# A two-stage attention on running sums: products and factors kept in PSUM, the difference on GpSimd, and half a step of the order turned

## The chip, the cores and the metric

One Trainium2 chip, all 8 cores. Each core works on its own sequence of 4096 positions; nothing is exchanged between them. The time is that of the slowest core for one execution, in microseconds on the device.

## What is computed

The input has 8 sequences of 4096 positions with 1024 features. Three layers follow each other, each on the layer-normed result of the one before and added to it: a quantized gated FFN (counted half), the attention, the same FFN again (counted half). The change touches the attention alone:

```python
V = x
K = jnp.exp(_linear(x, Wk1, bk1))
K_cum = jnp.cumsum(K, axis=1) + 1e-06
S = jnp.cumsum(K * V, axis=1) / K_cum
Q = jax.nn.sigmoid(_linear(x, Wq1, bq1))
O_ar = S * Q
E = jnp.concatenate([zero, V[:, 1:, :] - O_ar[:, :-1, :]], axis=1)
qk2_in = jnp.concatenate([zero, x[:, :-1, :]], axis=1)
K2 = _ma_k_activation(_linear(qk2_in, Wk2, bk2))   # a sigmoid
S2 = jnp.cumsum(K2 * E, axis=1)
Q2 = _ma_q_activation(Q)
Q2 = jnp.concatenate([zero, Q2[:, :-1, :]], axis=1)
O_ma = S2 * Q2
return _linear(O_ar + O_ma, Wproj, bproj)
```

There is no softmax over pairs: all sums run along the positions, so a feature is one partition and the positions lie along the free dimension.

## The kernel before, in words

Each engine has its own program, written out by hand: `tensor_program`, `vector_program`, `scalar_program`, `gpsimd_program` and `sync_program` (for the DMA issues). An engine works off its program strictly in order. They meet only in named semaphores: `T.wait_ge(s_k, s)` holds TensorE until ScalarE has counted `s_k` for step s. A wait is put on the instruction behind it; where several stand in a row, all but the last are instructions of their own on VectorE and ScalarE, and all are on the others.

The attention is cut into 8 chunks c of 512 positions and 8 blocks dc of 128 features, 64 steps s = 8c + dc. All tiles of a step are 128 x 512 f32. A step s does, by engine:

- TensorE (loop at L1020): `project` (L968) three times, wi = 0 keys into bank s % 2, wi = 1 queries into bank 2 + s % 2, wi = 2 second keys into bank 4 + s % 2, 8 matmuls each; before a bank is written again (two steps later) it waits for the ScalarE instruction that read it. Then from step 9 on one unit of `out_proj` (L989, 9 matmuls into bank 7) for the chunk before, eight units a chunk (`attn_units`, L725). In steps with dc >= 4 (called turning steps here) two `turn`s (L959) for the next chunk, each 4 transposes of 128 x 128 into bank 6. The other steps are called plain.
- ScalarE (L1879): `recip` (L1842) of step s - 1, which turns the key sum into its inverse by Ln and Exp with a table load ahead; `evac_k` (L1798, Exp from bank to the SBUF tile KB_), `evac_q` (L1809, a table load and Tanh into TQ), `evac_k2` (L1821, Tanh into the SBUF tile K2), `out_copy` (L1832) of bank 7, and then either `norm` (L1773) in plain steps or the copies of the two turns (L1780: each turned block is copied twice out of bank 6, to VB as the value and to XNT as matmul input). Bank 6 is single: the second turn waits for both copies of the first.
- VectorE (L1603): `sums` (L1482) of step s, the product key x value (KV) and two running sums over KB_ and KV in place, and `mix` (L1507) of step s - 1 in seven parts: 0 division, 1 first output OA, 2 the difference EB = V - OA shifted by one position, 3 times the second factor, 4 its running sum, 5 and 6 the second output, which lands in OB for the output projection. They are interleaved so that few instructions wait for the one before.
- GpSimd (L1966): seven copies of one column each, which carry the last value of a sum, or the column shifted by one, to the next chunk or step (kcc, kvc, s2c, oac, tqc and the first columns of OA and TQ), and in every second step the DMA issue that adds the output to x1s.

A running sum needs the last column of the same block one chunk earlier, 8 steps back, so sums of neighbouring steps don't depend on each other.

The second FFN (L906, f = 1) begins in the same banks once the attention is through; its first gates and ups wait for semaphores of steps 62 and 63.

Of the kernel before, what the change touches and what calls it, by code (L numbers as in the profile page):

```python
# [211 lines left out]
def emit(nc, st, L, counts):  # L212
# [47 lines left out]
    g_oa0, g_oac, g_s2c = sig("g_oa0"), sig("g_oac"), sig("g_s2c")  # L260
# [103 lines left out]
    def bank(b):  # L364
        return ps[:, b, :]
# [371 lines left out]
    def tensor_program():  # L737
# [65 lines left out]
        def gate_up(f, c, p):  # L803
# [5 lines left out]
            if f == 0 and c == 1 and p < 2:  # L809
                T.wait_ge(v_h, (0, 0, ORDER0[12 + p]))  # L810
            elif n >= 2:
                T.wait_ge(v_gate, (f, (n - 2) // NP, (n - 2) % NP))
            elif f == 1:
                T.wait_ge(s_k, NA * 8 - 2 + n)
# [10 lines left out]
            elif n >= 2:  # L825
                T.wait_ge(v_h, (f, (n - 2) // NP, (n - 2) % NP))
            elif f == 1:
                T.wait_ge(s_q, NA * 8 - 2 + n)
# [29 lines left out]
        def seven(c, b):  # L858
# [5 lines left out]
            if b == 0:  # L864
                if c > 0:
                    T.wait_ge(v_evac, (1, c - 1, "22"))
                else:
                    T.wait_ge(s_k2, NA * 8 - 1)
# [99 lines left out]
        def project(c, dc, wi):  # L968
# [3 lines left out]
            if s >= 2:  # L972
                T.wait_ge((s_k, s_q, s_k2)[wi], s - 2)
# [15 lines left out]
        def out_proj(c, u, b):  # L989
# [3 lines left out]
            elif u == 1:  # L993
                T.wait_ge(s_k2, NA * 8 - 2)
            elif u == 2:
                T.wait_ge(s_k2, NA * 8 - 1)
# [40 lines left out]
    def vector_program():  # L1037
# [444 lines left out]
        def sums(s, part):  # L1482
            c, dc = divmod(s, 8)
            r = s % 3
            if part == 0:
                V.wait_ge(s_k, s)
                V.wait_ge(s_vb, s)
                if s >= 3:
                    V.wait_ge(v_mix, (s - 3, "oa"))
                    V.wait_ge(g_kvc, s - 3)  # L1490
                else:
                    V.wait_ge(t_down, (0, NC - 1, 1, 3 + r))
                V.then_inc(ve.tensor_tensor(out=KV[r][:, :], in0=KB_[r][:, :], in1=VB[s % 12][:, :], op=ALU.mult),
                           v_kv, s)
            if part == 1:
                if c > 0:
                    V.wait_ge(g_kcc, s - 8)
                V.then_inc(ve.tensor_tensor_scan(out=KB_[r][:, :], data0=KB_[r][:, :], data1=KB_[r][:, :],
                                                 initial=kcc[:, dc:dc + 1], op0=ALU.add, op1=ALU.bypass), v_scank, s)
            if part == 2:  # L1500
                V.wait_ge(v_kv, s)
                if c > 0:
                    V.wait_ge(g_kvc, s - 8)
                V.then_inc(ve.tensor_tensor_scan(out=KV[r][:, :], data0=KV[r][:, :], data1=KV[r][:, :],
                                                 initial=kvc[:, dc:dc + 1], op0=ALU.add, op1=ALU.bypass), v_scankv, s)

        def mix(s, part):  # L1507
            c, dc = divmod(s, 8)
            r, e, vi = s % 3, s % 2, s % 12
            if part == 0:  # L1510
                V.wait_ge(s_rec, s)
                V.wait_ge(v_scankv, s)
                V.wait_ge(g_kvc, s)
                V.then_inc(ve.tensor_tensor(out=KV[r][:, :], in0=KV[r][:, :], in1=KB_[r][:, :], op=ALU.mult),
                           v_mix, (s, "s"))
            if part == 1:
                V.wait_ge(v_mix, (s, "s"))
                V.wait_ge(s_q, s)
                if s < 3:
                    V.wait_ge(s_round, (0, NC - 1, NP - 1))  # L1520
                    V.wait_ge(v_tq, (0, NC - 1, NP - 1))
                V.then_inc(ve.scalar_tensor_tensor(out=OA[r][:, 1:AT + 1], in0=TQ[r][:, 1:AT + 1], scalar=1.0,
                                                   in1=KV[r][:, :], op0=ALU.add, op1=ALU.mult), v_mix, (s, "oa"))
            if part == 2:
                V.wait_ge(v_mix, (s, "oa"))
                V.wait_ge(g_oa0, s)
                if s < 2:
                    V.wait_ge(t_down, (0, NC - 1, 1, NP - 1))
                V.then_inc(ve.tensor_tensor(out=EB[e][:, :], in0=VB[vi][:, :], in1=OA[r][:, 0:AT], op=ALU.subtract),
                           v_mix, (s, "sub" if c == 0 else "e"))  # L1530
                if c == 0:
                    V.wait_ge(v_mix, (s, "sub"))
                    V.then_inc(ve.memset(EB[e][:, 0:1], 0.0), v_mix, (s, "e"))
            if part == 3:
                V.wait_ge(v_mix, (s, "e"))
                V.wait_ge(s_k2, s)
                V.then_inc(ve.scalar_tensor_tensor(out=K2[r][:, :], in0=K2[r][:, :], scalar=1.0, in1=EB[e][:, :],
                                                   op0=ALU.add, op1=ALU.mult), v_mix, (s, "k2"))
            if part == 4:
                V.wait_ge(v_mix, (s, "k2"))  # L1540
# [520 lines left out]
```

## Time and profile before

| what | us |
|---|---|
| time, median of 3 runs (lowest, highest) | 3518.06 (3517.75, 3633.11) |
| the profiled execution's own time | 3518.55 |
| span of its slowest core, core 7 | 3517.5 |
| TensorE busy over the span | 3235.6 (92%) |
| VectorE busy | 2609.2 (74%) |
| ScalarE busy | 1820.2 (52%) |
| GpSimd busy | 711.9 (20%) |
| first to last projection matmul of the attention | 1575.3 to 2154.7 |

The profile is one execution, taken by the hardware profiler. Busy is the time in which an engine had an instruction under way; shares are of the span. PE is TensorE's matmul, PEld its weight load, DVE VectorE, ACT ScalarE, POOL GpSimd. In timeline rows the first number is the start in us from the span's start, the second the duration; what stands in brackets at the end is the idle time of the engine before and what ended it. The end of a VectorE or ScalarE instruction overlaps with the start of the next, so the time that it costs its engine is the distance between two starts.

### The profile page before, as it was taken

How to read it: one execution, taken by the hardware profiler on the slowest of the kernel's cores; microseconds unless marked ns; L12 is line 12 of the kernel's file. 1: busy time of each engine (PE TensorE's matmuls, PEld its weight loads, DVE VectorE, ACT ScalarE, POOL GpSimd, SP SyncE). 2: the span in 40 equal slices, each digit the busy share in tenths (PEclk: the TensorE clock that was granted, in tenths of full speed). 3: DMA queues.
4: the chain of work that ended last, by engine and by line, in shares of the span. 5: the costliest groups of instructions: out<-in, count | busy, mean ns of one | idle time of the engine just before them, and what ended most of it. 6: DMA issues, size and time to landing. Idle time of an engine off the chain costs nothing.

```text
span 3517.5 us, 62648 instructions; the slowest of 8 cores (3504.2 to 3517.5 us)
## 1 busy us (share of the span) xinstructions
PE 3235.6 (92%) x23318; PEld 2274.0 (65%) x23318; DVE 2609.2 (74%) x4705; ACT 1820.2 (52%) x2551; POOL 711.9 (20%) x1222
## 2 busy tenths in 40 slices
PE   1567999999999999998988898999999999999999
PEld 1444777777777777763434344877777777777775
DVE  4855777777777767658998997777777777777775
ACT  6773444444444444447888885444444444444442
POOL 0000000000000000003454443233333333333331
PEclk9888999999999999999999999999999999999999
DMA  7775311111111111180222324344444444444443
GB/s 251 270 226 175 138 43 43 43 44 43 51 46 43 42 37 37 49 150 31 52 55 52 77 42 120 92 125 127 129 129 127 124 133 135 125 125 125 137 125 133
DMA packets 112122, 356.38 MB, mean 101 GB/s; under 512 B 14033, under 2 KB 36561, under 8 KB 103122
## 3 DMA queue, kind: packets, MB, share of 16 engines
q1 hardware_dynamic: 98898, 327.22, 28.6%
q0 software_dynamic: 12928, 25.17, 4.6%
q8 instruction: 192, 3.15, 0.4%
q14 instruction: 104, 0.85, 0.1%
HBM read 290.47 MB, written 70.25 MB: 103 GB/s over the span
## 4 chain that ended last, share of the span: by engine, by line
PE 74%; DVE 11%; ACT 7%; issue 4%; DMA 3%; SPq 0%; POOL 0%; DVEq 0%; ACTq 0%; POOLq 0%
PE ps L832 22%; PE ps L818 21%; PE ps L853 12%; PE ps L887 9%; PE ps L985 5%; PE ps L1005 2%; DVE hring L1282 1%; DMA half<-wdt 1%; PE ps L902 1%; ACT L1846 1%; DMA stg<-wgt 1%; PE ps L964 1%; DVE tq L1325 1%; DVE stg L1074 1%; DVE pp L1256 1%
## 5 line engine op out<-in xcount | busy, mean ns | idle before, releaser
L818 PE MATMUL ps<-aq,wg 128*128 128x256 bf16 x7936 | 956.1, 274 | 20.8 <-DVE pp L1256 10.8
L832 PE MATMUL ps<-aq,wu 128*128 128x256 bf16 x7936 | 948.9, 273 | 11.4 <-DVE hring L1282 11.4
L818 PEld LDWEIGHTS ps<-aq,wg 128*128 128x128 fp8e4 x7936 | 777.2, 98 | 190.9 <-issue 32.7
L832 PEld LDWEIGHTS ps<-aq,wu 128*128 128x128 fp8e4 x7936 | 776.1, 98 | 106.8 <-issue 15.9
L1747 ACT ACTIVATE pp<-pp 128x512 f32<-128x512 f32 x496 | 312.4, 630 | 911.9 <-DVE pp L1256 910.5
L1256 DVE TENSOR_TENSOR pp<-ps,cgb 128x512 f32<-128x512 f32 x496 | 340.4, 686 | 428.6 <-PE ps L818 426.9
L853 PE MATMUL ps<-wd,hring 128*128 128x512 fp8e4 x2048 | 482.6, 383 | 34.5 <-ACT wd L1654 19.9
L1282 DVE TENSOR_TENSOR hring<-ps,pp 128x512 f32<-128x512 f32 x496 | 341.1, 688 | 151.9 <-PE ps L832 98.9
L1756 ACT ACTIVATE pp<-hring 128x512 f32<-128x512 f32 x496 | 313.3, 632 | 266.4 <-DVE hring L1282 266.4
L887 PE MATMUL ps<-wdf,hring 128*128 128x512 fp8e4 x1680 | 403.9, 381 | 0.0
L1752 ACT CAST hring<-tq 128x512 bf16<-128x512 int32 x512 | 312.5, 620 | 170.3 <-DVE tq L1325 169.0
L1325 DVE TENSOR_TENSOR tq<-hring,s2b 128x512 int32<-128x512 f32 x512 | 350.4, 725 | 10.3 <-ACT hring L1752 9.4
L853 PEld LDWEIGHTS ps<-wd,hring 128*128 128x128 bf16 x2048 | 200.6, 99 | 240.5 <-issue 45.7
L1243 DVE TENSOR_TENSOR mx<-mx,pp 128x512 f32<-128x512 f32 x465 | 327.6, 704 | 25.1 <-ACT pp L1756 24.6
L1932 POOL TENSOR_TENSOR hring<-hring 128x256 bf16<-128x256 bf16 x240 | 163.6, 682 | 806.7 <-ACT hring L1752 806.7
L1909 POOL DMA_DIRECT2D wgb<-wk1t x2 | 2.0, 1014 | 1495.6 <-PE ps L818 1495.6
L985 PE MATMUL ps<-xnt,wgb 128*128 128x512 bf16 x1024 | 252.0, 390 | 10.0 <-ACT xnt L1796 8.8
L887 PEld LDWEIGHTS ps<-wdf,hring 128*128 128x128 bf16 x1680 | 164.5, 98 | 149.0 <-issue 2.8
L985 PEld LDWEIGHTS ps<-xnt,wgb 128*128 128x128 bf16 x1024 | 101.9, 100 | 134.1 <-issue 21.9
L1937 POOL TENSOR_TENSOR hring<-hring 128x256 bf16<-128x256 bf16 x240 | 182.3, 760 | 0.1
L985 PE MATMUL ps<-xnt,wub 128*128 128x512 bf16 x512 | 122.9, 381 | 0.0
L1005 PE MATMUL ps<-wub,ob 128*128 128x512 bf16 x512 | 121.6, 380 | 0.0
(165 smaller groups left out, 3319.4 us busy)
## 6 DMA issues: line engine op xcount, KB each, us to landing
wdf<-wdf SPq DMA_DIRECT2D x120, 512.0 KB, 3.7
wdf<-wdf SPq DMA_DIRECT2D x120, 384.0 KB, 3.4
stg<-wut SPq DMA_DIRECT2D x21, 1024.0 KB, 12.6
stg<-wgt SPq DMA_DIRECT2D x16, 1024.0 KB, 17.5
xp<-x SPq DMA_DIRECT2D x32, 512.0 KB, 4.2
stg<-wdt SPq DMA_DIRECT2D x16, 1024.0 KB, 14.0
xr<-x SPq DMA_DIRECT2D x32, 512.0 KB, 4.4
x1s<-xr SPq DMA_DIRECT2D x32, 512.0 KB, 2.7
```

Of the source, the lines that this page charges most:

```text
L818: mm = te.matmul(out=ps[:, k, t2 * CT:(t2 + 1) * CT], lhsT=cols(WG, ic, i0), rhs=aq[c % 2][:, ic, :], start=(ic == 0), stop=(ic == 7))
L832: mm = te.matmul(out=ps[:, 2 + k, t2 * CT:(t2 + 1) * CT], lhsT=cols(WU, ic, i0), rhs=aq[c % 2][:, ic, :], start=(ic == 0), stop=(ic == 7))
L853: mm = te.matmul(out=bank(b + hf), lhsT=hq[sl][:, i2, t2 * 128:(t2 + 1) * 128], rhs=WD[:, 2 * pr + i2, hf * 512:(hf + 1) * 512], start=(pr ...
L887: mm = te.matmul(out=bank(bk), lhsT=a, rhs=W[:, o + w:o + w + 512], start=(one == 1 and pr == 0), stop=(pr == NP - 1), skip_group_check=(o ...
L985: mm = te.matmul(out=bank(2 * wi + b), lhsT=w[dc // 4][:, kc, dc % 4 * 128:dc % 4 * 128 + 128], rhs=XNT[c % 2][:, kc, off:off + AT], start ...
L1243: V.then_inc(ve.tensor_tensor(out=m[:, :, :], in0=m[:, :, :], in1=pp[b][:, :, :], op=ALU.max), v_max, (f, c, p))
L1256: V.then_inc(ve.tensor_tensor(out=pp[b][:, :, :], in0=two(bank(k)), in1=cgb[c % 2][:, :].unsqueeze(1).to_broadcast([128, 2, CT]), op=ALU.m ...
L1282: V.then_inc(ve.tensor_tensor(out=hs[f][sl][:, :, :], in0=two(bank(2 + k)), in1=pp[b][:, :, :], op=ALU.mult), v_h, (f, c, p))
L1325: V.then_inc(ve.tensor_tensor(out=tq[j % 2][:, :, :], in0=hs[f][sl][:, :, :], in1=s2b[c % 2][:, :].unsqueeze(1).to_broadcast([128, 2, CT]) ...
L1747: S.then_inc(se.activation(out=pp[n % 3][:, :, :], in_=pp[n % 3][:, :, :], func=AF.Silu), s_silu, (f, c, p))
L1752: S.then_inc(se.copy(out=hq[q][:, :, :] if f == 0 else two(hf[q][:, 0:512]), in_=tq[j % 2][:, :, :]), s_round, (f, c - 1, j))
L1756: S.then_inc(se.activation(out=pp[n % 3][:, :, :], in_=hs[f][ring(f, c, p)][:, :, :], func=AF.Abs), s_habs, (f, c, p))
```

## The change

Nothing of what is computed changes. Four things do:

- ScalarE writes the key, the second factor and the inverse of the key sum back into the PSUM banks that the projections came from. VectorE's products (key x value, the division, the second factor, the second output's first product) go to PSUM banks too, and the running sums read from there and write the SBUF tiles KB_, KV, K2. Their second input, which has no effect, is a broadcast one in place of the tile itself. The projections then wait for VectorE (`v_mix`, `v_scankv`) where they waited for ScalarE.
- The difference V - OA moves from VectorE (`mix` part 2) to GpSimd, ahead of the copies of its step.
- VectorE's order: key x value and its sum come one step later (for s - 1 in step s), the second output two steps later (s - 2); only the key sum is of step s itself.
- TensorE's order: turn, output projection, second keys of s, the other turn, keys and queries of s + 1. ScalarE copies the first turn between `evac_k` and `evac_q`.

```diff
@@ tensor_program, project
             if s >= 2:
-                T.wait_ge((s_k, s_q, s_k2)[wi], s - 2)
+                if wi == 0:
+                    T.wait_ge(v_mix, (s - 2, "oa"))
+                elif wi == 1:
+                    T.wait_ge(v_scankv, s - 2)
+                else:
+                    T.wait_ge(v_mix, (s - 2, "ob"))
@@ tensor_program, the loop over steps
-            if c < NA:
-                for wi in range(3):
-                    if s >= 2 or wi == 2:
-                        project(c, dc, wi)
+            turning = c + 1 < NA and dc >= 4
+            if turning:
+                turn(c + 1, 2 * (dc - 4))
             if s in units:
                 out_proj(*units[s], 7)
-            if c < NA and c + 1 < NA and dc >= 4:
-                turn(c + 1, 2 * (dc - 4))
+            if c < NA:
+                project(c, dc, 2)
+            if turning:
                 turn(c + 1, 2 * (dc - 4) + 1)
+            if 0 < s < NA * 8 - 1:
+                project((s + 1) // 8, (s + 1) % 8, 0)
+                project((s + 1) // 8, (s + 1) % 8, 1)
@@ vector_program, in place of sums and mix
+        def key_value(s):
+            V.wait_ge(s_k, s)
+            V.wait_ge(s_q, s)
+            V.wait_ge(s_vb, s)
+            V.then_inc(ve.tensor_tensor(out=bank(2 + b), in0=bank(b), in1=VB[s % 12][:, :], op=ALU.mult), v_kv, s)
+            V.wait_ge(v_kv, s)
...
+            V.then_inc(ve.tensor_tensor_scan(out=KV[r][:, :], data0=bank(2 + b), data1=ones[:, 0, 0:1].to_broadcast([128, AT]),
+                                             initial=kvc[:, dc:dc + 1], op0=ALU.add, op1=ALU.bypass), v_scankv, s)
+        def key_sum(s):
...
+            V.then_inc(ve.tensor_tensor_scan(out=KB_[r][:, :], data0=bank(b), data1=ones[:, 0, 0:1].to_broadcast([128, AT]),
+                                             initial=kcc[:, dc:dc + 1], op0=ALU.add, op1=ALU.bypass), v_scank, s)
+        def first_out(s):
+            V.wait_ge(s_rec, s)
+            V.wait_ge(v_scankv, s)
+            V.then_inc(ve.tensor_tensor(out=bank(b), in0=KV[r][:, :], in1=bank(b), op=ALU.mult), v_mix, (s, "s"))
+            V.wait_ge(v_mix, (s, "s"))
...
+            V.then_inc(ve.scalar_tensor_tensor(out=OA[r][:, 1:AT + 1], in0=TQ[r][:, 1:AT + 1], scalar=1.0,
+                                               in1=bank(b), op0=ALU.add, op1=ALU.mult), v_mix, (s, "oa"))
+        def second_sum(s):
+            V.wait_ge(s_k2, s)
+            V.wait_ge(g_e, (s, "e"))
+            V.then_inc(ve.scalar_tensor_tensor(out=bank(4 + b), in0=bank(4 + b), scalar=1.0, in1=EB[e][:, :],
+                                               op0=ALU.add, op1=ALU.mult), v_mix, (s, "k2"))
...
+            V.then_inc(ve.tensor_tensor_scan(out=K2[r][:, :], data0=bank(4 + b), data1=ones[:, 0, 0:1].to_broadcast([128, AT]),
+                                             initial=s2c[:, dc:dc + 1], op0=ALU.add, op1=ALU.bypass), v_scan2, s)
+        def second_out(s):
+            V.wait_ge(v_scan2, s)
+            V.wait_ge(g_tq0, s)
+            V.then_inc(ve.scalar_tensor_tensor(out=bank(4 + b), in0=TQ[r][:, 0:AT], scalar=1.0, in1=K2[r][:, :],
+                                               op0=ALU.add, op1=ALU.mult), v_mix, (s, "q2"))
...
+            V.then_inc(ve.scalar_tensor_tensor(out=OB[c % 2][:, dc, :], in0=bank(4 + b), scalar=K2SCALE / 4.0,
+                                               in1=OA[r][:, 1:AT + 1], op0=ALU.mult, op1=ALU.add),
+                       v_mix, (s, "ob"))
@@ vector_program, the loop over steps
+            if s > 0:
+                key_value(s - 1)
             if s == 1:
                 evac(0, NC - 1, 1)
+            if s > 1:
+                second_out(s - 2)
             if s > 0:
+                first_out(s - 1)
...
+            if live:
+                key_sum(s)
+            if s > 0:
+                second_sum(s - 1)
+            if s == NA * 8:
+                second_out(s - 1)
@@ scalar_program
-            S.then_inc(se.activation(out=KB_[r][:, :], in_=bank(b), func=AF.Exp, bias=bsb[:, 8 + dc:9 + dc]), s_k, s)
+            S.then_inc(se.activation(out=bank(b), in_=bank(b), func=AF.Exp, bias=bsb[:, 8 + dc:9 + dc]), s_k, s)
...
-            S.then_inc(se.activation(out=K2[r][:, :], in_=bank(4 + b), func=AF.Tanh, scale=0.5 * K2SCALE,
+            S.then_inc(se.activation(out=bank(4 + b), in_=bank(4 + b), func=AF.Tanh, scale=0.5 * K2SCALE,
...
+            S.wait_ge(v_kv, s)
+            S.then_inc(se.activation(out=bank(s % 2), in_=KB_[r][:, :], func=AF.Exp, scale=-1.0), s_rec, s)
...
                 evac_k(s)
+                if c + 1 < NA and dc >= 4:
+                    turn(c + 1, 2 * (dc - 4))
                 evac_q(s)
@@ gpsimd_program, the loop over steps
+            if s > 0:
+                q = s - 1
+                qd, qr = q % 8, q % 3
...
+                G.then_inc(ge.tensor_copy(out=OA[qr][:, 0:1], in_=oac[:, qd:qd + 1]), g_oa0, q)
+                G.wait_ge(v_scankv, q)
+                G.then_inc(ge.tensor_copy(out=kvc[:, qd:qd + 1], in_=KV[qr][:, AT - 1:AT]), g_kvc, q)
+                G.wait_ge(v_mix, (q, "oa"))
+                G.wait_ge(g_oa0, q)
...
+                G.then_inc(ge.tensor_tensor(out=EB[q % 2][:, :], in0=VB[q % 12][:, :], in1=OA[qr][:, 0:AT],
+                                            op=ALU.subtract), g_e, (q, "sub" if q < 8 else "e"))
...
+                G.then_inc(ge.tensor_copy(out=oac[:, qd:qd + 1], in_=OA[qr][:, AT:AT + 1]), g_oac, q)
```

In the second FFN the waits of the first two gates and ups, of `seven` and of `out_proj` on `s_k`, `s_q` and `s_k2` become waits on the same VectorE semaphores.

## Rows read from the trace of the kernel before

**Rows 1.** Busy time by window (window: us, PE, PEld, DVE, ACT, POOL, PEclk, DMA share, GB/s).

```profile
1800.00:1900.00 100.00, 92.46 (x427) 40.90 (x426) 91.75 (x114) 89.97 (x118) 47.76 (x86) 1.00 0.28 66
```

**Rows 2.** Timeline of VectorE, plain step s = 35 (start, us, engine, line, op).

```profile
1898.05 0.69 DVE L1514 TENSOR_TENSOR kv<-kv,kb 128x512 f32<-128x512 f32 x1
...
1899.86 1.28 DVE L1498 TENSOR_TENSOR_SCAN kb<-kb,sm 128x512 f32<-128x512 f32 x1
1901.05 0.67 DVE L1529 TENSOR_TENSOR eb<-vb,oa 128x512 f32<-128x512 f32 x1
1901.82 0.69 DVE L1537 SCALAR_TENSOR_TENSOR kk<-kk,eb 128x512 f32<-128x512 f32 x1
...
1904.99 0.69 DVE L1548 SCALAR_TENSOR_TENSOR eb<-tqa,kk 128x512 f32<-128x512 f32 x1
1905.72 0.69 DVE L1556 SCALAR_TENSOR_TENSOR ob<-eb,oa 128x512 bf16<-128x512 f32 x1
1906.33 0.68 DVE L1514 TENSOR_TENSOR kv<-kv,kb 128x512 f32<-128x512 f32 x1
```

**Rows 3.** Timeline of PE from a turn in s = 29 to a turn in s = 30.

```profile
1845.46 0.60 PE L964 MATMUL ps<-ident,xt 128*128 128x128 f32 x4
1847.43 0.63 PE L964 MATMUL ps<-ident,xt 128*128 128x128 f32 x4 [1.37 <-ACT xnt L1796]
...
1847.89 1.91 PE L985 MATMUL ps<-xnt,wgb 128*128 128x512 bf16 x8
...
1855.28 0.60 PE L964 MATMUL ps<-ident,xt 128*128 128x128 f32 x4
```

**Rows 4.** Timeline of ScalarE, turning step s = 31.

```profile
1858.94 1.28 ACT L1846 ACT_TABLE_LOAD   x1
...
1864.10 0.68 ACT L1829 ACTIVATE kk<-ps,sm 128x512 f32<-128x512 f32 x1
...
1865.29 0.59 ACT L1840 COPY out<-ps 128x512 f32<-128x512 f32 x1 [0.50 <-PE ps L1005]
...
1867.66 0.59 ACT L1788 COPY vb<-ps 128x512 f32<-128x512 f32 x1 [0.81 <-PE ps L964]
...
1868.76 1.28 ACT L1846 ACT_TABLE_LOAD   x1
```

**Rows 5.** Timeline of VectorE: the key-value product of steps 29, 37 and 45.

```profile
1844.17 0.68 DVE L1493 TENSOR_TENSOR kv<-kb,vb 128x512 f32<-128x512 f32 x1
...
1915.20 0.68 DVE L1493 TENSOR_TENSOR kv<-kb,vb 128x512 f32<-128x512 f32 x1
...
1987.92 0.68 DVE L1493 TENSOR_TENSOR kv<-kb,vb 128x512 f32<-128x512 f32 x1
```

**Rows 6.** Timeline of PE behind the second turn of s = 36.

```profile
1909.27 3.43 PE L985 MATMUL ps<-xnt,wgb 128*128 128x512 bf16 x8
```

**Rows 7.** Timeline of VectorE and GpSimd where one hands over to the other.

```profile
1856.67 1.28 DVE L1504 TENSOR_TENSOR_SCAN kv<-kv,sm 128x512 f32<-128x512 f32 x1
...
1857.87 1.26 DVE L1543 TENSOR_TENSOR_SCAN kk<-kk,sm 128x512 f32<-128x512 f32 x1
1858.08 1.02 POOL L1998 COPY sm<-kv 128x1 f32<-128x1 f32 x1 [1.96 <-DVE kv L1504]
...
1874.96 0.18 POOL L1990 COPY oa<-sm 128x1 f32<-128x1 f32 x1
...
1875.18 0.69 DVE L1529 TENSOR_TENSOR eb<-vb,oa 128x512 f32<-128x512 f32 x1 [0.48 <-POOL oa L1990]
```

**Rows 8.** One line's instructions: GpSimd, L1932 (duration ns min/median/max, first and last start).

```profile
L1932 POOL TENSOR_TENSOR hring<-hring x240: 657/668/1116, 2260.1 to 3443.8; 128x256 bf16<-128x256 bf16 x120
```

**Rows 9.** Timeline of VectorE in the second FFN.

```profile
2401.26 0.69 DVE L1256 TENSOR_TENSOR pp<-ps,cgb 128x512 f32<-128x512 f32 x1 [0.86 <-PE ps L818]
2401.87 0.68 DVE L1243 TENSOR_TENSOR mx<-mx,pp 128x512 f32<-128x512 f32 x1
```

**Rows 10.** Groups by line, VectorE, 1560 to 1960 us (busy us, mean ns | idle before).

```profile
L1334 DVE SCALAR_TENSOR_TENSOR xr<-ps,sm,xr 128x512 f32<-128x512 f32 x6 | 4.2, 745 | 7.4 <-PE ps L853 7.4
```

More of the change, by code:

```diff
@@ L1480, in ffn @@
                                                        op0=ALU.mult, op1=ALU.add), v_evac, (1, NC - 1, t2, hf_))
-        def sums(s, part):
+        def key_value(s):
             c, dc = divmod(s, 8)
[L1484 to L1505, printed above, removed]
@@ new lines, in key_value @@
+            r, b = s % 3, s % 2
+            V.wait_ge(s_k, s)
[3 more added lines that the diff above has]
+            V.wait_ge(v_kv, s)
+            if c > 0:
+                V.wait_ge(g_kvc, s - 8)
+            if s >= 3:
+                V.wait_ge(g_kvc, s - 3)
+            else:
+                V.wait_ge(t_down, (0, NC - 1, 1, 3 + r))
+            V.then_inc(ve.tensor_tensor_scan(out=KV[r][:, :], data0=bank(2 + b), data1=ones[:, 0, 0:1].to_broadcast([128, AT]),
+                                             initial=kvc[:, dc:dc + 1], op0=ALU.add, op1=ALU.bypass), v_scankv, s)
@@ new lines, in key_sum @@
+        def key_sum(s):
+            c, dc = divmod(s, 8)
+            r, b = s % 3, s % 2
+            V.wait_ge(s_k, s)
+            if c > 0:
+                V.wait_ge(g_kcc, s - 8)
+            if s < 3:
+                V.wait_ge(t_down, (0, NC - 1, 1, r))
+            V.then_inc(ve.tensor_tensor_scan(out=KB_[r][:, :], data0=bank(b), data1=ones[:, 0, 0:1].to_broadcast([128, AT]),
+                                             initial=kcc[:, dc:dc + 1], op0=ALU.add, op1=ALU.bypass), v_scank, s)
@@ L1606, in vector_program @@
             if s > 0:
-                mix(s - 1, 0)
-            if live:
-                sums(s, 0)
-            if s > 0:
-                mix(s - 1, 1)
-            if live:
-                sums(s, 1)
+                key_value(s - 1)
             if s == 1:
                 evac(0, NC - 1, 1)
+            if s > 1:
+                second_out(s - 2)
             if s > 0:
-                mix(s - 1, 2)
+                first_out(s - 1)
             if s == 1:
@@ L1621, in vector_program @@
                 row_factors(NC - 1, 1)
+            if live:
+                key_sum(s)
             if s > 0:
-                mix(s - 1, 3)
-            if live:
-                sums(s, 2)
-            if s > 0:
-                mix(s - 1, 4)
-                mix(s - 1, 5)
-                mix(s - 1, 6)
+                second_sum(s - 1)
+            if s == NA * 8:
+                second_out(s - 1)
             if s >= NA * 8 - 8:
@@ L1968, in gpsimd_program @@
             r = s % 3
+            if s > 0:
+                q = s - 1
+                qd, qr = q % 8, q % 3
+                if q >= 3:
+                    G.wait_ge(v_mix, (q - 3, "ob"))
+                else:
+                    G.wait_ge(s_round, (0, NC - 1, NP - 1))
+                    G.wait_ge(v_tq, (0, NC - 1, NP - 1))
+                if q >= 8:
+                    G.wait_ge(g_oac, q - 8)
+                if q >= 3:
+                    G.wait_ge(g_e, (q - 3, "e"))
+                G.then_inc(ge.tensor_copy(out=OA[qr][:, 0:1], in_=oac[:, qd:qd + 1]), g_oa0, q)
[3 more added lines that the diff above has]
+                G.wait_ge(g_oa0, q)
+                if q >= 2:
+                    G.wait_ge(v_mix, (q - 2, "k2"))
+                else:
+                    G.wait_ge(t_down, (0, NC - 1, 1, NP - 1))
+                G.then_inc(ge.tensor_tensor(out=EB[q % 2][:, :], in0=VB[q % 12][:, :], in1=OA[qr][:, 0:AT],
+                                            op=ALU.subtract), g_e, (q, "sub" if q < 8 else "e"))
+                if q < 8:
+                    G.wait_ge(g_e, (q, "sub"))
+                    G.then_inc(ge.memset(EB[q % 2][:, 0:1], 0.0), g_e, (q, "e"))
+                G.then_inc(ge.tensor_copy(out=oac[:, qd:qd + 1], in_=OA[qr][:, AT:AT + 1]), g_oac, q)
             if c < NA:
```

114 lines of the change are left out of this document (29 added, 85 removed).

## The prediction

> **What bounds the kernel now.** The change touches only the attention stage, so I first look for its place: in the table above the projection matmuls run from 1575 to 2155 us, 64 steps (chunk c of 512 positions, column block dc; s = 8c + dc). The two FFN stages around it are left alone, so whatever happens, the time moves by what 64 steps give. The second view is the busy time by window. In 100 us in the middle of the stage PE is busy 92.5, VectorE 91.7 and ScalarE 90.0 us [rows 1]: three engines are almost full, and no single one explains the time. So each kind of step has to be read by itself, in the timeline.
>
> Plain steps (dc 0 to 3): VectorE goes from one `mix` part 0 to the next in 1906.33 - 1898.05 = 8.28 us without a gap [rows 2]. Ten instructions fill it: three running sums and seven plain ones. The rows also give the pace: a plain instruction followed by an independent one holds the engine 0.61 us (1905.72 to 1906.33), with one wait for its own result 0.73 (1904.99 to 1905.72), with two waits 0.77 (1901.05 to 1901.82, a little shorter instruction, so 0.79 for one of 0.69), and a running sum 1.19 to 1.20 (1899.86 to 1901.05). PE needs less: from the K projection at 1847.89 to the turn at 1855.28, 7.39 us [rows 3].
>
> Turning steps (dc 4 to 7, with 2 x 4 transposes): the period is 1855.28 - 1845.46 = 9.82 us [rows 3], though VectorE could do 8.28. PE transposes block A, waits 1.37 us until ScalarE has copied bank 6, transposes block B [rows 3]. ScalarE in turn waits 0.50 us for the output projection and 0.81 us for block B; without those, its 9.82 us (1858.94 to 1868.76) would be 8.5 [rows 4]. PE without its wait: 9.82 - 1.37 = 8.45. So here the hand-over PE - ScalarE - PE on one bank is the bound, not an engine.
>
> A chunk of eight steps takes 71.03 or, every second time, 72.69 us [rows 5], mean 71.9; 4 x 8.28 + 4 x 9.8 = 72.3 agrees. In the longer ones a projection of 8 matmuls took 3.43 us in place of 1.91 [rows 6], TensorE at its lower clock of 1.2 GHz, after a wait in a turn.
>
> **The change part by part.** *Plain steps, VectorE.* The subtraction leaves it, and nine instructions remain. They now stand in four dependent pairs, which costs back part of what is saved. From the diff's order, with the gaps above: key-value product 0.79 (waits for its own result and a GpSimd copy), its running sum 1.20, second output's two products 0.73 + 0.61, first output's two products 0.79 + x, where x holds the key sum and ends when the second-factor product may start, then this product 0.79 and its running sum 1.20. Without GpSimd x would be 0.61 + 1.20 = 1.81. But that product needs the subtraction, and this starts only when `first_out` ends: 0.69 (the instruction), 0.13 until GpSimd starts (the kv sum ended at 1857.95, the copy began at 1858.08), the subtraction itself, and 0.04 back to VectorE (1875.14 to 1875.18) [rows 7]. Its price isn't in the trace. The nearest row is GpSimd's two-input operation on 256 bf16 elements, 668 ns; a one-element copy takes 0.18 us, so (0.668 - 0.18)/256 = 1.9 ns an element, and 512 make 0.97 + 0.18 = 1.15 us [rows 7, 8]. Ends: 0.67 (length costs nothing), and 2.12 (an f32 element costs twice a bf16 one). I take 1.15, the slope of the nearest row. Then x = 0.69 + 0.13 + 1.15 + 0.04 = 2.01, 0.20 of it waiting, and the step is 0.79 + 1.20 + 0.73 + 0.61 + 0.79 + 2.01 + 0.79 + 1.20 = 8.12 us: 0.16 less than before, not 0.61.
>
> *PSUM in place of SBUF.* Reading PSUM costs VectorE nothing in one place: the gate product from a bank takes 0.69 us and the next instruction starts 0.61 us later [rows 9]. In another an SBUF-PSUM product has a mean of 745 ns against 690 [rows 2, 10], so 0.055 more. Writing PSUM from VectorE or ScalarE isn't in the trace. Ends: 0 and 0.055 for each of nine instructions, 0.5 us a step; below nothing too, as a result in PSUM could come back sooner (I allow 0.05 for each of four pairs). I take 0, the row that has the same kind of plain product. ScalarE's three writes to PSUM I price at nothing, between -0.05 and +0.05 each: in plain steps ScalarE has room, in turning ones this moves its 8.5 us by 0.15 at most. The running sums get a broadcast one as second input; they stay 1.28 long.
>
> *Turning steps.* PE's order becomes turn A, output projection, K2 projection, turn B, K and Q of the next step. Between A and B lie now 17 of the 33 matmuls of the 7.39 us, 3.8 us, in which ScalarE copies A (1.10 us for both copies, 1867.66 to 1868.76 [rows 4]). PE's 1.37 and ScalarE's 1.31 us of waiting go, and what is late next is PE and ScalarE themselves: 8.45 and 8.5, ahead of VectorE's 8.12. I take 8.5. Past what are the moved things taken? K(s+1) now waits for `first_out` of s-1 (bank still in use) and K2(s) for `second_out` of s-2; behind each stand all later matmuls on PE, and behind those ScalarE. Counted from the start of the key-value product, `second_out` ends at 3.4 us and `first_out` at 4.8 us of an 8.12 us step; the four groups of matmuls take 7.39 us in all, so PE catches up 0.7 us a step and the waits cost nothing. ScalarE's second exponential must wait for the key-value product (it overwrites the key), done 0.7 us into the step, and is needed at 3.3 us; under 0.7 long, it fits. GpSimd: seven copies of 0.2 to 1.0 us, one DMA issue of 0.85 in two steps and the subtraction are under 6 us of 8.12. The key-value copy stands ahead of the subtraction in its queue but is done before `first_out` is. SP issues nothing new.
>
> *Chunk ends.* After the last turn B the K projection of the next chunk needs its copy. ScalarE does second factor 0.69, output copy 0.6 and the two copies 1.10 first, 2.4 us from the end of K2, while PE has 0.46 us of transposes: 1.9 us of waiting for each of seven chunk ends, to be paid in full since nothing there has more slack. 0.4 us for falling into step again.
>
> *Sum.* A chunk 1 to 6: 4 x 8.12 + 4 x 8.5 + 1.9 + 0.4 = 68.8 against 71.9, so 6 x -3.1 = -18.6. Chunks 0 and 7 have VectorE as bound in all steps (no output projection beside the turns, or no turns): 16 x -0.16 = -2.6. Start and tail: the pipeline is half a step deeper, +1. Together -20 us on the profiled execution's 3518.5 (span 3517.5): 3498. The median of the runs shown is 3518.1, the same within 0.5.
>
> In short form, with p for VectorE's step where it is the bound everywhere: 64p - 560.5 is what the time moves by (48 steps in six chunks against 6 x 71.9, less 6 x 0.4 for the ends, 16 against 8.28, +1). It is 0 at p = 8.76.
>
> **The rivals.**
> *Slower: the subtraction comes late.* The key sum starts 0.08 us before `first_out` ends, so it is under way when GpSimd wants to read. A one-element copy that began beside a running sum took 1.02 us in place of 0.18 and ended with it [rows 7]: GpSimd's access waits for the sum to end. If so here, the subtraction runs from 0.61 + 1.28 on: x = 1.89 + 0.13 + 1.15 + 0.04 = 3.21, p = 9.32, 64 x 0.56 = +36, 3555 us. If only its price is 2.12: p = 9.09, +21, 3540. With both, p = 10.29, +98, 3617. It decides from a subtraction that ends 0.64 us later than I take it. Against it: the sum that blocked had two SBUF inputs, the new one has one in PSUM. The Trainium skill, "SBUF — State Buffer", section Who interferes with whom, says that a VectorE instruction with at most one SBUF input (outside its two-port modes) leaves GpSimd's port alone. By the row read plainly the result is 3555, by that rule 3498.
>
> *PSUM costs.* 0.055 for each of nine instructions: p = 8.62, in turning steps too; 64p - 560.5 = -9: 3510. The Trainium skill, "VectorE: DVE Perf Modes", section The TRN2 errata, gives a fixed 120 cycles with a PSUM source and 58 without; as an estimate 0.065 us each, which would make it 3518. For it: the 745 ns; against: the 0.61 gap.
>
> *It doesn't do what it says.* The wait between A and B only moves, to K2 behind `second_out` or to bank 6, and turning steps stay at 9.8: only 40 plain steps gain 0.16, 3513. For it: three engines at 90% leave no room for an irregular step; against: the slacks above.
>
> *Faster.* The subtraction is done within 0.95 us and pairs cost 0.73: p = 7.74 in plain steps; turning 8.35. A chunk is 4 x 7.74 + 4 x 8.35 + 2.3 = 66.7, so 6 x -5.2 - 16 x 0.54 + 1 = -39: 3480. For it: a larger fixed part than 0.18 us would make the slope smaller; against: the subtraction has to come under 0.95 us.
>
> **How the numbers follow.** Forecast 0.47, subtraction late 0.20 (0.04 of it both causes), PSUM costs 0.12, only moved 0.06, faster 0.15. The range runs from 3474 (the faster case and a little) to 3545, which takes in the price end 2.12 and leaves out the blocked cases and the tail below, near 0.2. The forecast's own range is 3485 to 3510. 2% (70 us) is about what a measurement of this kernel can tell from no change. For a gain of that size the stage would need p under 7.7 with no chunk ends, VectorE's own 7.74 being the least: 0.03. Slower by more needs both causes: 0.05. The rest, 0.92, lies within.
>
> **What would show it.** Right: plain steps of about 8.1 us with VectorE waiting 0.2 us for GpSimd ahead of the second-factor product; turning steps 8.4 to 8.6 with no wait between transposes; a wait of PE near 1.9 us at chunk ends; subtraction about 1.15 us, copies back to 0.2 us except beside the one product with two SBUF inputs. Wrong: a subtraction that ends with the key sum plus its own length; plain products over 0.7 us; a period of 9.8 left; or a longer first FFN or second FFN, which I take as untouched.

## The result and the profile after

The changed kernel took 3502.55 us (median of five runs, 3500.26 to 3504.90) against 3518.06; the ratio is 0.9956, 95% interval 0.9940 to 0.9972. The forecast of 3498 missed by 4.5 us; the direction was right. The profiled execution has a span of 3502.2 us on core 5. Executions in which the cores of a die ran at a lower granted clock are left out of the ratios, of the times of the kernel before in the next section and of experiment 7's time; of experiment 2 only one was left, so it has no ratio. The steps come out as follows.

| | forecast | before | after |
|---|---|---|---|
| plain step | 8.12 | 8.28 | 8.29 |
| turning step | 8.5 | 9.4 to 9.8 (mean of a chunk's four) | 8.29 |
| chunk 1 to 6, mean | 68.8 | 71.7 | 68.5 |
| loss at a chunk end (chunk less 8 steps) | 2.3 | | 0.7 to 2.7, mean 2.2 |
| last eight steps of the stage, change | -1.3 | | +5.7 |

The chunks are counted from the first output of s = 7 to that of s = 55. The 71.9 of the prediction was the mean of two chunks.

Busy time by window, which answers to [rows 1] (the same columns): PE is 1.7 fuller, VectorE 3.4 and GpSimd 11.6 us emptier.

```profile
1800.00:1900.00 100.00, 94.17 (x434) 41.44 (x433) 88.37 (x104) 89.96 (x118) 36.18 (x100) 1.00 0.30 59
```

A whole step of VectorE in its timeline, a turning one, against [rows 2]:

```profile
1857.54 0.67 DVE L1497 TENSOR_TENSOR ps<-ps,vb 128x512 f32<-128x512 f32 x1
1858.31 1.28 DVE L1505 TENSOR_TENSOR_SCAN kv<-ps,sm,ones 128x512 f32<-128x512 f32 x1
1859.51 0.68 DVE L1559 SCALAR_TENSOR_TENSOR ps<-tqa,kk 128x512 f32<-128x512 f32 x1
1860.22 0.69 DVE L1566 SCALAR_TENSOR_TENSOR ob<-ps,oa 128x512 bf16<-128x512 f32 x1
1860.83 0.68 DVE L1525 TENSOR_TENSOR ps<-kv,ps 128x512 f32<-128x512 f32 x1
1861.62 0.69 DVE L1532 SCALAR_TENSOR_TENSOR oa<-tqa,ps 128x512 f32<-128x512 f32 x1
1862.22 1.28 DVE L1517 TENSOR_TENSOR_SCAN kb<-ps,sm,ones 128x512 f32<-128x512 f32 x1
1863.81 0.70 DVE L1541 SCALAR_TENSOR_TENSOR ps<-ps,eb 128x512 f32<-128x512 f32 x1 [0.31 <-POOL eb L1988]
1864.62 1.28 DVE L1550 TENSOR_TENSOR_SCAN kk<-ps,sm,ones 128x512 f32<-128x512 f32 x1
1865.82 0.67 DVE L1497 TENSOR_TENSOR ps<-ps,vb 128x512 f32<-128x512 f32 x1
```

From 1857.54 to 1865.82 are 8.28 us, the gaps are within 0.02 of those of the prediction (0.77, 1.20, 0.71, 0.61, 0.79, x, 0.81, 1.20) but for x, which is 1863.81 - 1861.62 = 2.19 in place of 2.01. GpSimd's timeline in the same step, and one copy of the next, against [rows 7], says why:

```profile
1862.52 1.26 POOL L1988 TENSOR_TENSOR eb<-vb,oa 128x512 f32<-128x512 f32 x1 [2.30 <-DVE oa L1532]
...
1868.01 0.50 POOL L1981 COPY sm<-kv 128x1 f32<-128x1 f32 x1 [1.63 <-DVE kv L1505]
```

The subtraction takes 1.26 us (all 64 between 1.259 and 1.279) where 1.15 was taken, and starts 0.21 after the end of the first output (1861.62 + 0.69 = 1862.31) where 0.13 was. So the whole plain gain of 0.16 is gone.

ScalarE's timeline over a turning step, against [rows 4]:

```profile
1856.91 1.28 ACT L1842 ACT_TABLE_LOAD   x1
...
1863.10 0.65 ACT L1825 ACTIVATE ps<-ps,sm 128x512 f32<-128x512 f32 x1
1863.67 0.60 ACT L1836 COPY out<-ps 128x512 f32<-128x512 f32 x1
...
1865.25 1.28 ACT L1842 ACT_TABLE_LOAD   x1
```

No row in it has a wait: 8.34 us without a gap, where the prediction had 8.5. Two chunk ends in PE's timeline, the second with VectorE's beside it:

```profile
1862.80 0.60 PE L964 MATMUL ps<-ident,xt 128*128 128x128 f32 x4
1865.38 1.91 PE L990 MATMUL ps<-xnt,wgb 128*128 128x512 bf16 x8 [1.98 <-ACT xnt L1800]
...
1930.19 0.60 PE L964 MATMUL ps<-ident,xt 128*128 128x128 f32 x4
1933.04 3.55 PE L990 MATMUL ps<-xnt,wgb 128*128 128x512 bf16 x8 [2.25 <-ACT xnt L1800]
...
1947.43 0.70 DVE L1525 TENSOR_TENSOR ps<-kv,ps 128x512 f32<-128x512 f32 x1 [2.57 <-ACT ps L1846]
```

The first K projection of the next chunk waits 1.98 or 2.25 us (1.9 forecast); over the seven chunk ends it is 1.98 to 2.27, and 2.68 at the first. Behind the first wait shown it ran at 2.4 GHz (1.91 us) and VectorE's step became 8.99; behind the second at 1.2 GHz (3.55), and the step became 10.94. Of the seven chunk ends four are of the second kind, wholly or in part, the last among them. At the first one the step of 10.95 comes one later, behind a wait of PE of 3.00 us for VectorE's output.

### The profile page after: what moved, and what is told of

It is laid out like the page before. It is cut to its first block, busy times and chain, and to the rows that moved or that the text cites. A ratio compares the mean times of both kernels' runs of the same rounds, so it can differ in the third digit from the quotient of the medians.

```text
span 3502.2 us, 62681 instructions; the slowest of 8 cores (3486.3 to 3502.2 us)
## 1 busy us (share of the span) xinstructions
PE 3241.3 (93%) x23318; PEld 2273.9 (65%) x23318; DVE 2578.2 (74%) x4633; ACT 1814.1 (52%) x2551; POOL 638.8 (18%) x1294
## 4 chain that ended last, share of the span: by engine, by line
PE 70%; DVE 14%; issue 7%; ACT 4%; DMA 3%; POOL 2%; SPq 0%; DVEq 0%; POOLq 0%; ACTq 0%
PE ps L832 22%; PE ps L818 21%; PE ps L853 12%; PE ps L887 9%; POOL eb L1988 2%; PE ps L990 2%; DVE ps L1525 1%; DMA half<-wdt 1%; DVE hring L1290 1%; DVE ps L1559 1%; DVE ps L1497 1%; DVE oa L1532 1%; DVE ps L1541 1%; PE ps L1010 1%; PE ps L902 1%
```

## Experiments

Each edit is against the changed kernel unless it says otherwise. Experiments 1 to 4, 5 to 8 and 9 and 10 ran on three chips. The kernel before, run beside them, had medians of 3519.4, 3519.3 and 3518.9 there, with single executions from 3516.5 to 3524; the changed version that ran on two of the chips (experiment 8) differs by 1.8 us. Steps and chunks of an experiment are read on the slowest core, unless it says otherwise.

**1. The turn's split alone**, in the kernel before:

```diff
@@ tensor_program (K projection, then turn A, then the rest)
+                    if wi == 0 and c + 1 < NA and dc >= 4:
+                        turn(c + 1, 2 * (dc - 4))
...
-                turn(c + 1, 2 * (dc - 4))
@@ scalar_program: the same turn moved between evac_k and evac_q
```

> The kernel before, with one thing of the change alone: the first turn of a turning step moved behind the K projection on TensorE, and its copies between evac_k and evac_q on ScalarE. Everything stays in SBUF, the difference stays on VectorE. Theory A (the gain of the change is the split of the two turns): the 24 turning steps that have an output projection beside them fall from 9.5 to 9.8 us to 8.3 to 8.6, no PE wait of 1.3 us between the transposes is left, and the time is 3488 to 3500 us, as good as the whole change or better. Theory B (the gain is the work taken from VectorE and the PSUM banks; the wait in a turn only moves): within 5 us of 3518.

Measured: 3492.87 us, ratio 0.9930 (0.9914 to 0.9945). PE's timeline:

```profile
1838.57 0.60 PE L964 MATMUL ps<-ident,xt 128*128 128x128 f32 x4
1839.01 1.91 PE L985 MATMUL ps<-xnt,wgb 128*128 128x512 bf16 x8
1840.75 0.62 PE L964 MATMUL ps<-ident,xt 128*128 128x128 f32 x4
```

One projection between the two transposes is enough. Turning steps take 8.39 to 8.52 (once 8.86), plain ones 8.27 to 8.40, a chunk 67.4 to 67.7. PE still waits for ScalarE's copies in two places of a chunk, 1.66 us in the first turning step and 1.57 ahead of the next chunk's K projection, but VectorE's step at a chunk end is 8.46, so that costs almost nothing. This part alone gives more than the whole change; the other parts together cost 9.7 us on top of it.

**2. The turns adjacent again**, behind the K2 projection, and ScalarE's copies of both at the end of its step, with everything else changed:

```diff
-            if turning:
-                turn(c + 1, 2 * (dc - 4))
...
             if turning:
+                turn(c + 1, 2 * (dc - 4))
                 turn(c + 1, 2 * (dc - 4) + 1)
```

> The changed kernel with the two turns of a step together again, behind the K2 projection on TensorE and at the end of the step on ScalarE. All else of the change is kept. Theory A: turning steps go back to 9.4 us or more, 24 x 1.2 = 29 us are lost, 3525 to 3535. Theory B: the turns are hidden anyway, 3500 to 3508.

Measured: 3543.37 us, one execution. PE's timeline:

```profile
1871.24 0.60 PE L964 MATMUL ps<-ident,xt 128*128 128x128 f32 x4
1873.74 0.63 PE L964 MATMUL ps<-ident,xt 128*128 128x128 f32 x4 [1.90 <-ACT xnt L1799]
```

The wait between the transposes is back, at 1.90 us (1.37 before, [rows 3]); turning steps take 10.34 (three of four), a chunk 75.1. By this one execution the split is worth 41 us in the changed kernel. The direction is theory A's, its size was too small.

**3. The difference back on VectorE**, between key sum and second-factor product:

```diff
+            V.then_inc(ve.tensor_tensor(out=EB[e][:, :], in0=VB[s % 12][:, :], in1=OA[r][:, 0:AT],
+                                        op=ALU.subtract), v_mix, (s, "sub" if c == 0 else "e"))
-                G.then_inc(ge.tensor_tensor(out=EB[q % 2][:, :], in0=VB[q % 12][:, :], in1=OA[qr][:, 0:AT],
-                                            op=ALU.subtract), g_e, (q, "sub" if q < 8 else "e"))
```

> The changed kernel with the difference back on VectorE, between the key sum and the second-factor product, and all of the rest kept. From the start of the first output to the start of the second-factor product the changed kernel takes 2.20 us (it waits for GpSimd); here it is 0.60 + 1.20 + 0.77 = 2.57. Theory A (GpSimd's part gives back most of what it takes over): a step of 8.66 us in place of 8.29, 60 x 0.37 = +22, 3520 to 3528. Theory B (all of the 0.61 us of the instruction are worth their time): +37 and more, 3538 or over. Theory C (the step is bound by PE or ScalarE, VectorE's 8.29 is by chance): 3502 to 3508.

Measured: 3524.13, ratio 1.0015 (1.0004 to 1.0026), as theory A had it. VectorE's timeline, the division in two steps:

```profile
1878.50 0.69 DVE L1525 TENSOR_TENSOR ps<-kv,ps 128x512 f32<-128x512 f32 x1
...
1887.15 0.69 DVE L1525 TENSOR_TENSOR ps<-kv,ps 128x512 f32<-128x512 f32 x1
```

The step is 8.66 us (8.65 here), 0.37 longer: 64 x 0.37 = 24 against 21.6 measured. GpSimd's subtraction, though VectorE waits 0.31 us for it, is worth these 21.6 us within the new order. Without it the new order is 0.38 longer than the old one's 8.28, with it they are level.

**4. The key sum with two SBUF inputs**, the rival's lock made on purpose (the sum then adds ones in place of the keys):

```diff
-            V.then_inc(ve.tensor_tensor_scan(out=KB_[r][:, :], data0=bank(b), data1=ones[:, 0, 0:1].to_broadcast([128, AT]),
+            V.then_inc(ve.tensor_tensor_scan(out=KB_[r][:, :], data0=ones[:, 0, 0:1].to_broadcast([128, AT]), data1=ones[:, 0, 0:1].to_broadcast([128, AT]),
```

> The changed kernel, but the key sum reads both its inputs from SBUF (a broadcast one twice) in place of one from PSUM: it sums ones, not keys, so that part of the computation is left out. Instructions and waits are as many as before. Lock theory (a VectorE instruction with two SBUF inputs holds up GpSimd's reads, one with a PSUM input doesn't): the difference, issued while the key sum is under way, ends only 1.3 us after it, from first output to second-factor product 3.3 us in place of 2.20, a step of 9.4 us, 60 x 1.1 = +66, 3560 to 3575, and the difference shows about 2.3 us long or starts 1 us later. Other theory (GpSimd and VectorE share nothing that matters here): 3502 within 5, the difference 1.27 us long.

Measured: 3543.59, ratio 1.0072 (1.0056 to 1.0088). VectorE's timeline, then GpSimd's:

```profile
1875.28 1.28 DVE L1517 TENSOR_TENSOR_SCAN kb<-ones,sm 128x512 f32<-128x512 f32 x1
1877.65 0.70 DVE L1541 SCALAR_TENSOR_TENSOR ps<-ps,eb 128x512 f32<-128x512 f32 x1 [1.10 <-POOL eb L1988]
```

```profile
1875.57 2.05 POOL L1988 TENSOR_TENSOR eb<-vb,oa 128x512 f32<-128x512 f32 x1 [2.29 <-DVE oa L1532]
```

The running sum is as long as before, 1.28, but the subtraction beside it takes 2.05 in place of 1.26 and ends 1.06 us after the sum (1877.62 against 1876.56). The step is 9.07, the time 41 us more. So the lock is real, it hangs on the sum's inputs, and the changed kernel escapes it since its sum reads a bank. Only its size was too large in the theory: 1.06 follows the sum, not 1.27, and 3543.59 lies below the 3560 to 3575 expected.

**5. The key-value product where VectorE waits.** The product of s goes between key sum of s and second-factor product of s - 1; its running sum stays behind:

```diff
             if s > 0:
-                key_value(s - 1)
+                value_sum(s - 1)
...
                 key_sum(s)
+                key_value(s)
```

> The changed kernel, with the key-value product of step s (the product alone, not its sum) moved forward on VectorE to stand between the key sum of s and the second-factor product of s - 1. It then covers the wait for GpSimd's difference (0.39 us: 2.20 from first output to second-factor product against 0.60 + 1.20) and no longer waits for its own sum behind it (0.79 becomes 0.60). Theory A (these two gaps are where the 0.61 us that VectorE was relieved of went): VectorE's step is 7.7 us, plain steps fall from 8.29 to 7.7 to 7.9, turning ones to 8.2 to 8.3 where ScalarE and PE are the bound; 32 + 16 steps by 0.45 give 3480 to 3490. Rival (PE and ScalarE are just behind VectorE in all steps): 3497 to 3503.

Measured: 3491.01, ratio 0.9915 (0.9893 to 0.9938), 11.5 us under the changed kernel and 1 above the range of theory A. VectorE's timeline, two divisions and, one step on, the product:

```profile
1892.80 0.69 DVE L1530 TENSOR_TENSOR ps<-kv,ps 128x512 f32<-128x512 f32 x1
...
1900.45 0.69 DVE L1530 TENSOR_TENSOR ps<-kv,ps 128x512 f32<-128x512 f32 x1
...
1903.68 0.70 DVE L1497 TENSOR_TENSOR ps<-ps,vb 128x512 f32<-128x512 f32 x1 [0.56 <-ACT tqa L1824]
```

The wait of 0.31 goes, and the product no longer stands straight ahead of its own sum; what each of the two is worth wasn't measured apart. A plain step that nothing else holds up takes 7.66, a turning one 8.33 to 8.34, with VectorE now waiting for ScalarE. At a chunk end two steps take 9.6 and 9.45, and a chunk 67.75 (one of them 66.1).

**6. The last transposition of a chunk early**, ahead of the K2 projection, and ScalarE's copies of it ahead of its copy of K2:

```diff
+            if turning and dc == 7:
+                turn(c + 1, 7)
             if c < NA:
                 project(c, dc, 2)
-            if turning:
+            if turning and dc < 7:
                 turn(c + 1, 2 * (dc - 4) + 1)
```

> The changed kernel, with the last turn of a chunk (dc = 7) ahead of the K2 projection on TensorE and its copies ahead of evac_k2 on ScalarE, so that the next chunk's K projection finds them done. If the chunk ends cost what they do since PE waits some 2 us for these copies (and, in five of seven, since it then runs a projection at the lower clock): steps of 10.95 us go, chunk ends cost 0.7 at most, 5 x 2 + 2 x 0.3 = 10 us less, 3490 to 3495. If the output projection ahead of K2 is the cause: 3500 to 3504.

Measured: 3502.45, ratio 0.9951 (0.9934 to 0.9968), no gain: the 3490 to 3495 expected of the wait for the copies was missed. Two chunk starts in PE's timeline:

```profile
1877.42 0.37 PE L1008 MATMUL ps<-bp,on 3*128 3x512 bf16 x1 [2.30 <-DVE ob L1568]
1877.73 3.38 PE L1010 MATMUL ps<-wub,ob 128*128 128x512 bf16 x8
...
1946.48 0.37 PE L1008 MATMUL ps<-bp,on 3*128 3x512 bf16 x1 [2.02 <-DVE ob L1568]
1946.78 1.90 PE L1010 MATMUL ps<-wub,ob 128*128 128x512 bf16 x8
```

The wait for ScalarE's copy is down to 0.6 us, and PE runs ahead of VectorE. One step later it stands at the first output projection of the finished chunk, which needs VectorE's last output: a wait of 2.0 to 2.4 us (3.0 the first time) took the old one's place, and in three of seven cases half the clock behind it. The step costs 9.35 or, in three of chunks 1 to 6, 11.0.

**7. The output projection behind the K2 projection in every step:**

```diff
-            if s in units:
-                out_proj(*units[s], 7)
             if c < NA:
                 project(c, dc, 2)
+            if s in units:
+                out_proj(*units[s], 7)
```

> The changed kernel, with the output projection behind the K2 projection on TensorE in every step, not ahead of it. Behind a chunk end K2 is then 2.06 us earlier. If that place is what lets PE's wait through to VectorE: chunk ends cost 0 to 0.6 us in place of 2.65 or 0.7, 3490 to 3497. If the wait for the copies is paid in any order: 3500 to 3504. A loss is possible where ScalarE then waits for the output projection ahead of its copies of the second turn, 28 x 0.3 = 8 us at most.

Measured: 3515.45, ratio 0.9990 (0.9977 to 1.0003), 13 us worse than the changed kernel; 8 was the most that was expected. A chunk end does get shorter (9.45 in place of 10.9), but the other steps get longer. ScalarE copies the projection's result right behind K2 and its queue goes on only then:

```profile
1892.51 0.66 ACT L1825 ACTIVATE ps<-ps,sm 128x512 f32<-128x512 f32 x1 [0.29 <-PE ps L990]
1894.66 0.59 ACT L1836 COPY out<-ps 128x512 f32<-128x512 f32 x1 [1.49 <-PE ps L1010]
```

It waits 27 us for that in 400 (32 times), and VectorE waits for the inverse behind it, 17.0 us in place of 11.6. PE waits longer too: 27.5 us for VectorE's second output, in place of 13.6 in the same 400. Whether a later place for the copy in ScalarE's queue would mend it wasn't run, nor which of the two waits costs more.

**8. Edits 5 and 6 together.**

> The changed kernel with the two edits together: key-value product early (e5) and last turn early (e6). If the two gains are independent they add up: 3502.5 - 15 - 10 = 3478, within 6. If PE and ScalarE are the bound once VectorE's step is short, less: 3484 to 3490. Either way it should beat the kernel with the turn alone, 3493.

Measured: 3477.70, ratio 0.9879 (0.9860 to 0.9898); again beside experiment 10, 3475.87, ratio 0.9879 (0.9862 to 0.9895). No kernel here is faster: it is 25 us under the changed one and 15 under experiment 1. A chunk takes 65.72. Edit 6, worth nothing alone, is worth 13 us here: VectorE, now at 7.66 in plain steps, delivers the chunk's last output sooner, and the wait of PE is 0.94 at five of the last six places (1.16 at the other) in place of 2.0 to 2.4, with the full clock behind it. ScalarE's timeline over a turning step:

```profile
1894.12 1.28 ACT L1826 ACT_TABLE_LOAD   x1
...
1902.46 1.28 ACT L1826 ACT_TABLE_LOAD   x1
```

Twelve instructions without a gap fill these 8.34 us, as long as VectorE's period there. ScalarE bounds the turning steps.

**9. Edit 6, and the output projection behind K2 only in the second step of a chunk:**

```diff
-            if s in units:
+            if s in units and dc != 1:
                 out_proj(*units[s], 7)
...
                 project(c, dc, 2)
+            if s in units and dc == 1:
+                out_proj(*units[s], 7)
```

> The changed kernel with the last transposition of a chunk ahead of its K2 projection (as in the run with that alone, 3502.45), and in the second step of each chunk, where the first output projection of the chunk just finished stands, that projection behind the K2 projection. Theory A (the last transposition was one of two things that hold TensorE at a chunk's end; the other is that TensorE, being ahead, waits 2.0 to 2.3 us for VectorE's last output of the chunk, and then runs the output projection, at half the clock in three of six cases, before the K2 projection that ScalarE and VectorE need next): both wait for the same output, so the K2 projection comes 1.7 to 3.4 us earlier at no cost, VectorE's wait (0.91 or 2.60 us) goes, the step that took 9.35 or 11.05 us takes 8.3 to 8.6, and the time is 3502 less 4 x 1.0 and 3 x 2.7, 3490 (3487 to 3495). Rival B (the moved output projection only holds up ScalarE's copy of it and the projections of the following step, as when it was moved in every step): no gain, 3500 to 3507.

Measured: 3496.99, ratio 0.9939 (0.9924 to 0.9954): 5.5 us less than edit 6, but on another chip and with intervals that overlap, where theory A expected 12. PE's timeline at the same two places:

```profile
1875.20 1.91 PE L990 MATMUL ps<-xnt,wgb 128*128 128x512 bf16 x8 [2.28 <-DVE ob L1570]
...
1942.17 2.88 PE L990 MATMUL ps<-xnt,wgb 128*128 128x512 bf16 x8 [2.01 <-DVE ob L1570]
```

The lower clock can't be moved out of the way: it now falls on the K2 projection (2.88), and such a step, four of six here, still costs 10.5 or 10.6; the others fall from 9.35 to 8.95. The mean of the eight cores from the first output of s = 1 to that of s = 55 is 463.5 us against 465.2 in edit 6, and 79.5 against 79.4 in the last eight steps. So the traces show 1.7 us for this edit; the slowest core of edit 6 was 2.7 behind already at the first output of s = 1, up to which the two kernels don't differ.

**10. Edit 9 on top of experiment 8.**

> The fastest kernel so far (product between the sums, last transposition early; 3477.7) with the same exchange in the second step of each chunk. Theory A: there K2 is evacuated 0.76 us late and VectorE waits 0.55 us; that goes, 0.6 to 0.8 us in each of seven chunks, 3473 (3470 to 3476). Rival B: 3477 to 3482.

Measured: 3476.34, ratio 0.9880 (0.9865 to 0.9895), no gain over the repeat beside it, whose text was:

> The fastest kernel so far once more, beside the one above on the same chip: 3477.7 within 3, and 4 to 5 us above it by theory A, no difference by rival B.

Theory A missed. The step that took 8.38 takes 7.95, and the next two 7.91 and 8.48 in place of 7.66 and 8.33: given back at once. In the repeat ScalarE waits 0.77 us for the K2 projection there; here it waits 0.38 for the moved output projection and 0.30 for the next K2, which is rival B.

## Why the prediction was right, and where it was not

*What bounds the turning steps: right.* It was the wait between the two transposes (experiments 1 and 2), and it did not move elsewhere in full: "only moved" falls.

*Plain step: the mechanism right, two terms mis-sized.* VectorE does wait for GpSimd just there. The subtraction costs 1.26, not 1.15: the slope came from a row of half the length and of bf16 numbers. The hand-over is 0.21, not 0.13. With the way back, 0.03 in place of 0.04, x is 0.18 longer, more than the gain of 0.16, so 64 steps gained nothing.

*PSUM at no cost: right.* Groups by line over 1660 to 2060 us, after (columns: busy us, mean ns, idle before):

```profile
L1541 DVE SCALAR_TENSOR_TENSOR ps<-ps,eb 128x512 f32<-128x512 f32 x47 | 32.9, 700 | 15.4 <-POOL eb L1988 14.9 <-POOL eb L1992 0.5
L1532 DVE SCALAR_TENSOR_TENSOR oa<-tqa,ps 128x512 f32<-128x512 f32 x47 | 32.4, 690 | 4.9
L1525 DVE TENSOR_TENSOR ps<-kv,ps 128x512 f32<-128x512 f32 x47 | 32.3, 687 | 11.6 <-ACT ps L1846 11.6
L1825 ACT ACTIVATE ps<-ps,sm 128x512 f32<-128x512 f32 x47 | 30.8, 656 | 20.8 <-PE ps L990 20.8
L1807 ACT ACTIVATE ps<-ps,sm 128x512 f32<-128x512 f32 x47 | 30.3, 644 | 2.0 <-PE ps L990 1.9
L1846 ACT ACTIVATE ps<-kb 128x512 f32<-128x512 f32 x47 | 28.3, 601 | 4.3
```

And the same three of ScalarE before:

```profile
L1829 ACT ACTIVATE kk<-ps,sm 128x512 f32<-128x512 f32 x45 | 30.7, 682 | 0.0
L1807 ACT ACTIVATE kb<-ps,sm 128x512 f32<-128x512 f32 x45 | 30.2, 672 | 0.0
...
L1849 ACT ACTIVATE kb<-kb 128x512 f32<-128x512 f32 x45 | 28.4, 632 | 1.4
```

VectorE's products with a bank at either end take 0.67 to 0.70 us as in [rows 2]; ScalarE's writes to a bank are about 0.03 us shorter. The Trainium skill's fixed cost for a PSUM source ("VectorE: DVE Perf Modes", The TRN2 errata) isn't borne out by these rows. (By the prediction's own formula 0.065 for each of nine instructions gives p = 8.705 and 3515, not the 3518 that it says.)

*Turning step: right, 0.2 too long.* Forecast 8.5, measured 8.29: ScalarE's three writes took 0.09 off, and its 8.34 and VectorE's 8.28 came out almost level. The other 0.07 of ScalarE's round isn't accounted for.

*The lock: the rival's condition is real.* By experiment 4 it costs 41 us where it acts. What the Trainium skill says in "SBUF — State Buffer", Who interferes with whom, the runs agree with: beside the sum with one SBUF input 1.26 us, beside that with two 2.05. The one copy that stands beside a product of two SBUF tiles takes 0.50 in place of 0.18, which fits; no other instruction was seen to wait for it.

*Chunk ends: the mean right, the make-up wrong.* 1.9 of waiting is 2.0 to 2.7. But there is slack: where the clock holds, the step loses only 0.7 to 1.0. Where TensorE falls to 1.2 GHz behind the wait it loses 2.65 (1.5 at the last). The "0.4 for falling into step" stood for a cost of another kind. That a chunk came out at 68.5 against 68.8 is the sum of errors of both signs: 4 x +0.17, 4 x -0.21, -0.1.

*Chunks 0 and 7: wrong, and the largest miss.* The step that failed is "Chunks 0 and 7 have VectorE as bound in all steps". From the first output of s = 1 to that of s = 7 the time rose by 0.8 us. From the first output of s = 55 to that of s = 63 it rose by 5.7 us on the slowest core; over all eight cores it was 76.9 before and 79.4 to 82.6 after. PE in that stretch:

```profile
2093.66 3.65 PE L990 MATMUL ps<-xnt,wgb 128*128 128x512 bf16 x16 [1.99 <-DVE ob L1566]
...
2104.58 6.57 PE L990 MATMUL ps<-xnt,wgb 128*128 128x512 bf16 x16 [3.38 <-DVE ob L1566]
```

VectorE does the second FFN's preparation there besides, and the K2 projection, which since the change waits for the second output of s - 2, stands at the head of PE's queue; 16 matmuls then took 6.57 us in place of 3.65. Experiment 5 shortens the seven periods of the key-value product behind s = 56 from 74.3 to 65.0 us; experiment 1, whose projections wait for ScalarE's copies as before, has 67.7, and the kernel before 68.4. That it is this wait and not another part of the change wasn't tested alone.

*The sum: close to the forecast in part by luck.* To the first output of s = 1 the change adds 2.4 us; 1.3 of them stand ahead of the attention, whose first projection starts at 1576.6 against 1575.3, and the rest is the +1 of the prediction. From there to the first output of s = 55 it takes off 18.0, of which chunks 1 to 6 are 18.8 (forecast 18.6); the last chunk gives back 5.7. By then it is 9.9, where the prediction had 20. But the first gate of the second FFN comes 12.2 us earlier, and the span is 15.3 shorter, so 5.4 us come from behind the attention's last first output, in a stretch that the prediction took as untouched. One fall of the clock less in the second FFN is 1.7 of them. What stands behind the other 3.7 stays open. It is no more than the cores of one execution differ by: from that output to the end it is 1347.5 to 1351.4 us on the eight cores before, 1344.7 to 1347.5 after.

## What to carry to other kernels

When two engines hand one bank back and forth, put other work of the same engines between the halves, on both queues: that one edit gave 25 us, and the rest of the change around it lost 10. When an instruction moves to a slower engine, look for work to put in the wait that it leaves; one product moved by half a step, into the wait and away from the sum that needs it, was worth 11.5 us. A hand-over at a stage boundary isn't priced by the wait alone: removing it shows the wait behind it, so an edit can be worth nothing alone and 13 us beside another that shortens this second wait.

## What the runs showed of the hardware

- At which of its two clocks TensorE runs after a wait of about 2 us can't be told from the wait's length in these runs: behind 2.30 us the next eight matmuls ran at 1.2 GHz (3.38 us), behind 2.28 at 2.4 (1.91); behind 2.02 at 2.4, behind 2.01 partly at 1.2 (2.88). Waits of 0.94 (experiments 8 and 10) had the full clock behind them every time.
- GpSimd's f32 subtraction of 128x512 takes 1.26 to 1.28 us beside a running sum with one SBUF input, against 0.67 for VectorE's own [rows 2], and 2.05 beside one with two.
- A running sum whose second input is a broadcast one and whose first is a bank takes 1.28 us, as the sum over two SBUF tiles did.
